# Stage orders from one computed list, replaced by five fixed tables

### What does this kernel compute?

```python
# per batch: x (2048, 512), ctx (77, 1024), 8 heads; feed-forward weights 1408 wide
x = x + tanh(g_xattn) * attention(q=layernorm(x), k, v=split(ctx), masked)
def fp4_quant_dequant(x):          # blocks of 16 along the last axis
    scale = max(abs(xb)) / 6.0
    return nearest_of_grid(abs(xb / scale)) * sign * scale
gate = fp4_linear(layernorm(x), w_gate); up = fp4_linear(layernorm(x), w_up)
h = silu(gate) * up
x = x + tanh(g_ffn) * fp4_linear(h, w_down)     # fp4_linear quantizes input and weight
```

### What does the change do?

The functions that made ORDER and the filler counts are gone. Five tables stand in their place, one for each engine (SYNC, VECTOR, GPSIMD, SCALAR, TENSOR), and each engine walks through its own. They were found by a search over single moves in a model with durations and hand-over times of a trace. Fillers are entries W in TensorE's table, with their count; they sum to 127, beside the 36 that stand ahead of it. The stores of the output become eight entries (OS) at the end of the sync engine's table. The instructions of a stage and the waits in it are the same.

```diff
-PACES, LATENCY, PATIENCE = (900, 2200, 5900, 4900, 200), 280, 100
-URGENT = {'W': -18600, 'G': -10900, ...}
...
-def make_order(tiles):
...
-def kept_warm(order, tiles):
...
+SYNC_STEPS = """
+XD1 WD0 V0 WB0 XD2 WA1 WE0 XD3 WD1 WB1 WA2 WE1 WD2 XD4 WB2 WA3 WE2 XD5 WD3 WB3 WA4 WE3 XD6 WB4 WA5 WD4 WE4
...
+VECTOR_STEPS = """
+LN0 B0 WS0 LN1 SM0 SM1 RS0 RS1 LN2 Y0 WS1 Y1 SM2 Z0 SM3 RS2 WQ0 LN3 RS3 XS0 Y2 WS2 Y3 XQ0 SM4 Z1 SM5 RS4
+WQ1 RS5 LN4 Y4 WS3 Y5 XS1 SM6 Z2 SM7 RS6 WQ2 RS7 WS4 Y6 LN5 Y7 LN6 SM8 XL0 WQ3 SM9 RS8 XQ1 RS9 WS5 Y8 XS2
+Y9 Z3 SM10 Z4 SM11 RS10 XL1 XS3 XQ2 RS11 WS6 XQ3 Y10 LN7 XL2 HM0 SM12 WQ4 Y11 HM1 Z5 XL3 HS0 SM13 RS12 XS4
...
+GPSIMD_STEPS = """
+LP0 LP1 LP2 WU0 XP0 WG0 LP3 XU0 WU1 WL0 XP1 WG1 LP4 XG0 WU2 WL1 XU1 WG2 WU3 LP5 XP2 WG3 WL2 XG1 WL3 XU2
+XP3 LP6 XU3 XG2 WU4 XG3 LP7 XP4 WG4 WU5 HU0 XU4 XP5 HG0 HU1 XG4 XU5 WL4 XG5 HG1 XP6 WG5 WU6 HU2 WL5 XU6
...
+TENSOR_STEPS = """
+QT0 W5 SC0 W1 SC1 W12 PT0 W7 PT1 W2 PV0 QT1 PV1 SC2 W4 SC3 W1 QT2 W8 PT2 W4 PV2 W4 PT3 W4 PV3 SC4 W5 SC5
+W14 PT4 QT3 W2 PV4 PT5 W4 PV5 SC6 W2 SC7 W1 QT4 W15 PT6 W2 XT0 W2 PT7 PV6 W1 PV7 SC8 W2 SC9 W19 PT8 QT5 W3
+PT9 PV8 W1 PV9 SC10 XT1 SC11 W2 GU0 PT10 GU1 PT11 QT6 PV10 XT2 PV11 SC12 XT3 GU2 SC13 GU3 PT12 QT7 GU4
...
+def steps(table):
+    return [(step.rstrip("0123456789"), int(step[len(step.rstrip("0123456789")):])) for step in table.split()]
...
-    ORDER = make_order(T)
-    KEPT = kept_warm(ORDER, T)
-    TURNS = [("K", 0)] + [stage for stage in ORDER if stage[0] in TURN_READ]
+    TURNS = [("K", 0)] + [stage for stage in steps(TENSOR_STEPS) if stage[0] in TURN_TAKEN]
...
-            for stage, n in ORDER:
+            for stage, n in steps(GPSIMD_STEPS):
...
-                keep_warm(KEPT.get((stage, n), 0))
-                if stage == "QT":
+                if stage == "W":
+                    keep_warm(n)
+                elif stage == "QT":
...
```

More of the change, by code:

```diff
@@ L60 @@
 SPLIT = {20, 21, 22}
-PACES, LATENCY, PATIENCE = (900, 2200, 5900, 4900, 200), 280, 100
-URGENT = {'W': -18600, 'G': -10900, 'D': 25100, 'B': -18600, 'S': 2000, 'Z': -11300, 'X': 2900, 'H': 15000, 'A': -77200, 'E': 35200, 'Q': -1400, 'L': 11300, 'Y': 10500, 'P': 32300}
 CODE_ROW, CODE_GAP, TOP_ROW, TOP_GAP = 32, 2, 4, 1
-ISSUE, FIRST_ISSUES = 550, 4200
-ARRIVAL = {"XD": 2300, "V": 2500, "WA": 2700, "WD": 3000, "WB": 2200, "WE": 2700}
 def gapped_size(n, row, gap):
@@ L168, in hT_slots @@
     return slot, after
[L171 to L280, removed]
@@ L284 @@
-TURN_READ = {"QT": "QC", "PT": "PC", "XT": "XL", "HT": "HL"}
-TABLE, TABLE_LOAD = {"EX": "exp", "SI": "silu"}, 1290
-KEEP, KEEP_NS, KEEP_MOST, KEEP_COLS = 0.7, 110, 24, 256
-def make_order(tiles):
[L300 to L342, removed]
-        order.append((start, len(order), s))
-        ready.remove(s)
-        for f in followers[s]:
-            missing[f] -= 1
-            if not missing[f]:
-                ready.append(f)
-    assert len(order) == len(stages)
-    return [s for _, _, s in sorted(order)]
@@ L353, in kept_warm @@
-def kept_warm(order, tiles):
-    stages = stages_of(tiles)
-    free, end, counts = {"SP": FIRST_ISSUES, "PE": 6000}, {}, {}
-    for s in order:
-        engine, ns, before = stages[s]
-        start = max([free.get(engine, 0)] + [end[b] + (LATENCY if stages[b][0] != engine else 60) for b in before])
-        if s[0] == "DN":
-            break
-        if engine == "PE":
-            counts[s] = min(int(KEEP * (start - free["PE"]) / KEEP_NS), KEEP_MOST)
-        free[engine] = start + ns
-        end[s] = free[engine] + ARRIVAL.get(s[0], 0)
-    return counts
+TURN_TAKEN = ("QT", "PT", "XT", "HT")
@@ new lines @@
+KEEP_COLS = 256
+SYNC_STEPS = """
+XD1 WD0 V0 WB0 XD2 WA1 WE0 XD3 WD1 WB1 WA2 WE1 WD2 XD4 WB2 WA3 WE2 XD5 WD3 WB3 WA4 WE3 XD6 WB4 WA5 WD4 WE4
+WD5 WA6 XD7 WD6 WB5 WE5 WB6 WA7 WE6 WD7 WA8 WB7 WE7 WD8 WB8 WA9 WE8 WA10 WB9 WE9 WD9 WA11 WB10 WE10 WA12
+WB11 WD10 WE11 WD11 WA13 WB12 WE12 WD12 WB13 WD13 WA14 WE13 WB14 WD14 WA15 WE14 WA16 WB15 WE15 WD15 WB16
+WD16 WE16 WA17 WB17 WE17 WD17 OS0 OS1 OS2 OS3 OS4 OS5 OS6 OS7
+"""
+VECTOR_STEPS = """
+LN0 B0 WS0 LN1 SM0 SM1 RS0 RS1 LN2 Y0 WS1 Y1 SM2 Z0 SM3 RS2 WQ0 LN3 RS3 XS0 Y2 WS2 Y3 XQ0 SM4 Z1 SM5 RS4
@@ new lines @@
+WQ1 RS5 LN4 Y4 WS3 Y5 XS1 SM6 Z2 SM7 RS6 WQ2 RS7 WS4 Y6 LN5 Y7 LN6 SM8 XL0 WQ3 SM9 RS8 XQ1 RS9 WS5 Y8 XS2
+Y9 Z3 SM10 Z4 SM11 RS10 XL1 XS3 XQ2 RS11 WS6 XQ3 Y10 LN7 XL2 HM0 SM12 WQ4 Y11 HM1 Z5 XL3 HS0 SM13 RS12 XS4
+RS13 HM2 HQ0 HM3 HS1 XQ4 Y12 XS5 HL0 Y13 WQ5 XQ5 SM14 Z6 HQ1 XL4 WS7 HM4 HM5 SM15 XL5 HS2 XS6 RS14 WQ6 HL1
+HQ2 RS15 HM6 HM7 WS8 HS3 Y14 XQ6 HL2 Y15 Z7 HQ3 HM8 HM9 WQ7 DO0 HS4 HM10 WS9 XS7 XL6 HQ4 DO1 XQ7 HL3 WS10
+XL7 HM11 HL4 HM12 WQ8 HS5 HQ5 DO2 HM13 WS11 HS6 HM14 HQ6 WQ9 HL5 HM15 HS7 DO3 HM16 WS12 HQ7 HM17 HS8 WQ10
@@ new lines @@
+HM18 HQ8 HL6 HM19 HL7 DO4 HS9 HM20 WS13 WQ11 HM21 HQ9 HS10 DO5 HQ10 HM22 WQ12 HM23 WS14 HL8 HS11 HM24 HL9
+DO6 HM25 HQ11 HS12 WS15 WQ13 HL10 HQ12 WS16 DO7 WQ14 HM26 HM27 HS13 HL11 WQ15 HQ13 HM28 HM29 DO8 HS14 HM30
+WS17 WQ16 HM31 HS15 DO9 HQ14 HL12 HM32 HM33 HL13 HQ15 DO10 HS16 DO11 HM34 HM35 HQ16 HL14 HS17 HL15 HM36
+HQ17 HM37 HS18 DO12 HQ18 HL16 HL17 HM38 HM39 DO13 WQ17 HS19 HM40 HS20 HQ19 DO14 HL18 HM41 HS21 HM42 DO15
+HQ20 HS22 HQ21 DO16 HM43 HQ22 HL19 HL20 HS23 HM44 DO17 HQ23 HS24 HL21 HM45 HL22 HL23 HQ24 DO18 HS25 HL24
@@ new lines @@
+DO19 HM46 HQ25 HM47 HS26 DO20 HL25 HQ26 DO21 HL26 DO22 DO23
+"""
+GPSIMD_STEPS = """
+LP0 LP1 LP2 WU0 XP0 WG0 LP3 XU0 WU1 WL0 XP1 WG1 LP4 XG0 WU2 WL1 XU1 WG2 WU3 LP5 XP2 WG3 WL2 XG1 WL3 XU2
+XP3 LP6 XU3 XG2 WU4 XG3 LP7 XP4 WG4 WU5 HU0 XU4 XP5 HG0 HU1 XG4 XU5 WL4 XG5 HG1 XP6 WG5 WU6 HU2 WL5 XU6
+HG2 WU7 WG6 HU3 XP7 HG3 XG6 WG7 HU4 WU8 XU7 HG4 XG7 WL6 WL7 HU5 WG8 HG5 WU9 HU6 WL8 HG6 WG9 HU7 WU10 HG7
+HU8 WG10 WU11 HG8 WL9 WL10 HU9 WG11 HG9 HU10 WU12 WL11 WU13 HG10 WG12 HU11 WL12 HG11 HU12 WG13 WU14 WL13
@@ new lines @@
+HG12 WG14 WU15 HU13 WL14 WU16 HG13 WG15 HU14 HG14 HU15 WG16 WU17 WL15 WL16 HG15 HU16 HG16 HU17 HG17 HU18
+HG18 WG17 HU19 HU20 WL17 HG19 HG20 HU21 HU22 HG21 HG22 HU23 HG23 HU24 HG24 HU25 HG25 HU26 HG26
+"""
+SCALAR_STEPS = """
+Q0 QC0 EX0 Q1 EX1 PC0 PC1 QC1 Q2 EX2 WR0 EX3 QC2 PC2 XN0 PC3 Q3 XR0 WC0 EX4 WR1 EX5 PC4 PC5 QC3 XN1 WC1 Q4
+EX6 WR2 EX7 QC4 PC6 PC7 WC2 XH0 XR1 WR3 EX8 Q5 EX9 PC8 WC3 PC9 XN2 QC5 EX10 XH1 XR2 XN3 EX11 Q6 PC10 SI0
+PC11 XR3 QC6 XH2 WR4 SI1 Q7 XH3 EX12 XN4 EX13 SI2 PC12 HR0 SI3 QC7 XR4 WC4 XN5 PC13 HH0 WR5 XR5 XH4 HR1
@@ new lines @@
+SI4 SI5 EX14 XH5 XN6 EX15 WC5 HH1 WR6 HR2 SI6 SI7 PC14 XR6 PC15 HH2 SI8 SI9 HR3 WR7 WC6 SI10 HH3 XN7 XH6
+HR4 WC7 WR8 XR7 XH7 HH4 SI11 SI12 HR5 SI13 WC8 SI14 WR9 HR6 HH5 SI15 SI16 HH6 SI17 HR7 WR10 SI18 WC9 HR8
+HH7 WC10 SI19 WR11 HH8 SI20 SI21 HR9 WC11 WR12 HR10 SI22 SI23 WR13 WC12 SI24 HH9 SI25 HH10 HR11 HH11 WC13
+SI26 HR12 SI27 WR14 WC14 WR15 SI28 HR13 SI29 SI30 SI31 WR16 HH12 WC15 HR14 HH13 SI32 SI33 HR15 WC16 HH14
+SI34 HH15 WR17 SI35 HR16 SI36 HR17 SI37 HR18 HH16 SI38 HH17 SI39 SI40 HH18 HR19 WC17 HR20 SI41 SI42 SI43
@@ new lines @@
+HH19 HR21 HH20 HR22 HH21 SI44 HH22 HR23 SI45 HR24 HH23 SI46 HR25 HH24 SI47 HR26 HH25 HH26
+"""
+TENSOR_STEPS = """
+QT0 W5 SC0 W1 SC1 W12 PT0 W7 PT1 W2 PV0 QT1 PV1 SC2 W4 SC3 W1 QT2 W8 PT2 W4 PV2 W4 PT3 W4 PV3 SC4 W5 SC5
+W14 PT4 QT3 W2 PV4 PT5 W4 PV5 SC6 W2 SC7 W1 QT4 W15 PT6 W2 XT0 W2 PT7 PV6 W1 PV7 SC8 W2 SC9 W19 PT8 QT5 W3
+PT9 PV8 W1 PV9 SC10 XT1 SC11 W2 GU0 PT10 GU1 PT11 QT6 PV10 XT2 PV11 SC12 XT3 GU2 SC13 GU3 PT12 QT7 GU4
+PV12 PT13 HT0 SC14 PV13 XT4 GU5 SC15 XT5 DN0 GU6 HT1 GU7 PT14 GU8 PT15 PV14 HT2 PV15 GU9 DN1 GU10 HT3 DN2
@@ new lines @@
+XT6 GU11 DN3 GU12 XT7 HT4 DN4 GU13 DN5 GU14 DN6 GU15 HT5 GU16 DN7 HT6 GU17 DN8 GU18 HT7 GU19 DN9 GU20 HT8
+GU21 DN10 GU22 DN11 GU23 HT9 GU24 DN12 GU25 HT10 DN13 GU26 DN14 HT11 GU27 DN15 GU28 HT12 GU29 DN16 GU30
+DN17 HT13 GU31 DN18 GU32 DN19 GU33 HT14 DN20 GU34 DN21 GU35 DN22 HT15 DN23 GU36 DN24 GU37 HT16 DN25 GU38
+HT17 DN26 GU39 DN27 GU40 DN28 HT18 GU41 DN29 GU42 DN30 HT19 DN31 GU43 DN32 HT20 DN33 GU44 DN34 HT21 DN35
+HT22 GU45 DN36 HT23 DN37 GU46 DN38 HT24 DN39 GU47 DN40 HT25 DN41 DN42 DN43 HT26 DN44 DN45 DN46 DN47
@@ L614, in _ @@
             load_rows(0)
-            for stage, n in ORDER:
+            for stage, n in steps(SYNC_STEPS):
                 if stage == "XD" and n > 0:
@@ L649, in _ @@
                                        [blocks, each, 2 * outputs])).then_inc(scales_spread[n % 2], 16)
-                if stage == "DO" and SUMS[n][1] == len(PARTS) - 1:
-                    t = 2 * SUMS[n][0] + SUMS[n][2]
-                    sync.wait_ge(out_made, n + 1)
+                if stage == "OS":
+                    number = [m for m, (_, part, _) in enumerate(SUMS) if part == len(PARTS) - 1][n]
+                    t = 2 * SUMS[number][0] + SUMS[number][2]
+                    sync.wait_ge(out_made, number + 1)
                     sync.dma_start(out[t * P:(t + 1) * P, :], x1[:, t, :]).then_inc(out_stored, 16)
@@ L749, in _ @@
                 act.activation(kT[rows, :, half, :], src, ACT.Copy, scale=DH ** -0.5).then_inc(kT_made, 1)
-            for stage, n in ORDER:
```

(10 more changed lines are left out.)

### What does the profiler show before the change?

One profiled execution on the slowest core, in us unless ns is written; L12 is line 12 of the kernel. 1 busy time (PEld: TensorE's weight loads), 2 busy tenths in 40 slices (PEclk: granted clock), 3 DMA queues, 4 the chain that ended last, 5 costly groups with the idle time before them and its releaser, 6 DMA issues.

```text
span 283.9 us, 4499 instructions; the slowest of 8 cores (278.5 to 283.9 us)
## 1 busy us (share of the span) xinstructions
PE 268.3 (94%) x1471; PEld 223.8 (79%) x1471; DVE 193.0 (68%) x505; ACT 131.4 (46%) x268; POOL 195.1 (69%) x188
## 2 busy tenths in 40 slices
PE   7948999897999999999999999999999999999975
PEld 6737778676888888888888888888888888889964
DVE  3556999997979898896856577565572554546732
ACT  2453775783978587434443544343362222122310
POOL 7118779979869978898899698979789222122310
PEclk9995999999999999999999999999999999999999
DMA  6698255173742423034564135534120000010112
GB/s 134 180 247 256 73 188 150 54 215 99 197 150 74 121 76 119 1 111 141 150 186 148 42 104 140 160 75 99 53 70 0 0 2 0 0 39 37 40 74 111
DMA packets 16399, 29.23 MB, mean 103 GB/s; under 512 B 7339, under 2 KB 7595, under 8 KB 16376
## 3 DMA queue, kind: packets, MB, share of 16 engines
q1 hardware_dynamic: 16000, 28.93, 34.8%
q10 hardware_dynamic: 376, 0.01, 0.1%
HBM read 25.75 MB, written 3.18 MB: 102 GB/s over the span
## 4 chain that ended last, share of the span: by engine, by line
PE 75%; DVE 12%; DMA 8%; SPq 1%; issue 1%; POOL 1%; DVEq 0%; POOLq 0%
PE gu L1063 14%; PE gu L1065 14%; PE gu L1064 14%; PE down L1087 7%; PE down L1089 7%; PE down L1088 7%; PE tr L998 6%; DMA w_rows<-w_by_rows 3%; DMA x<-x 3%; PE att L1045 2%; DMA w_spread<-spread 2%; PE att L1032 2%; DVE w_scales L844 2%; DVE columns L870 2%; DVE columns L905 1%
## 5 line engine op out<-in xcount | busy, mean ns | idle before, releaser
L1063 PE MATMUL gu<-wgu_hi,xT_hi 128*128 128x512 f32 (+1 forms) x192 | 73.8, 384 | 0.1
L1065 PE MATMUL gu<-wgu_hi,xT_lo 128*128 128x512 f32 (+1 forms) x192 | 71.7, 373 | 0.0
L1064 PE MATMUL gu<-wgu_lo,xT_hi 128*128 128x512 f32 (+1 forms) x192 | 71.4, 372 | 0.0
L676 POOL TENSOR_TENSOR h<-h,scales 128x512 f32<-128x512 f32 (+2 forms) x27 | 24.4, 903 | 38.5 <-DVE scales L853 38.4
L823 ACT ACTIVATE h<-gu 128x256 f32<-128x256 f32 (+1 forms) x48 | 17.4, 366 | 62.7 <-PE gu L1065 48.0
L960 DVE TENSOR_TENSOR h<-gu,h 128x256 f32<-128x256 f32 (+1 forms) x48 | 18.7, 392 | 38.7 <-ACT h L823 38.5
L1065 PEld LDWEIGHTS gu<-wgu_hi,xT_lo 128*128 128x128 f32 x192 | 36.1, 188 | 6.6
L714 POOL TENSOR_TENSOR w_in<-codes,w_spread 128x1024 f32<-128x1024 f16 (+1 forms) x18 | 40.1, 2230 | 1.4 <-DVE codes L860 1.3
L1063 PEld LDWEIGHTS gu<-wgu_hi,xT_hi 128*128 128x128 f32 x192 | 36.4, 189 | 6.0 <-issue 0.2
L1064 PEld LDWEIGHTS gu<-wgu_lo,xT_hi 128*128 128x128 f32 x192 | 36.2, 189 | 5.8
L709 POOL TENSOR_TENSOR w_in<-w_in,w_spread 128x1024 f32<-128x1024 f32 (+1 forms) x18 | 34.4, 1915 | 8.9 <-DMA w_spread<-spread 8.8
(11 more groups left out here) (88 smaller groups left out, 480.2 us busy)
## 6 DMA issues: line engine op xcount, KB each, us to landing
w_rows<-w_by_rows SPq DMA_DIRECT2D x15, 512.0 KB, 4.3
w_in<-w_by_chunks SPq DMA_DIRECT2D x15, 512.0 KB, 4.3
w_spread<-spread SPq DMA_DIRECT2D x6, 512.0 KB, 5.3
w_spread<-spread SPq DMA_DIRECT2D x10, 256.0 KB, 3.7
x<-x SPq DMA_DIRECT2D x8, 256.0 KB, 5.0
out<-x SPq DMA_DIRECT2D x8, 256.0 KB, 2.0
spread<-w_scales SPq DMA_DIRECT2D x30, 32.0 KB
w_rows<-w_by_rows SPq DMA_DIRECT2D x3, 256.0 KB, 2.7
```

The source lines that it names most:

```text
L676: pool.tensor_tensor(blocks(buf), blocks(src[:, 0:n]), of_blocks(of[:, 0:n // BLOCK]), ALU.mult).then_inc(done, 1)
L1063: pe.matmul(dst, xT_hi[:, t, k, :], hi, start=(k == 0), stop=False)
L1064: pe.matmul(dst, xT_hi[:, t, k, :], lo, start=False, stop=False)
L1065: last = pe.matmul(dst, xT_lo[:, t, k, :], hi, start=False, stop=(k == KD - 1))
```

### How long did it take before?

| what | before |
|---|---|
| median of 3 runs (lowest, highest) | 287.55 us (286.29, 287.95) |
| the profiled execution's own time | 286.06 us |
| its span, slowest core (all cores) | 283.9 us (278.5 to 283.9) |
| TensorE (PE) busy | 268.3 us, 94% |
| GpSimd (POOL) busy | 195.1 us, 69% |
| VectorE (DVE) busy | 193.0 us, 68% |
| ScalarE (ACT) busy | 131.4 us, 46% |
| filler products (L1005) | 219, 31.3 us busy |
| shares of the chain that ended last | PE 75%, DVE 12%, DMA 8%, POOL 1% |

### What happened to the run time?

Faster: a run takes 2.9% less time than it did.

The changed kernel took 278.94 us (median of 4 runs, 277.73 to 280.40), the kernel before 287.69 us beside it: a ratio of 0.971 (95% interval 0.965 to 0.977), faster. Every median in this document leaves out slow executions, in most of which the cores of one die show a lower clock (in one, 319.2 us with four cores at 0.81 to 0.85).

What follows compares the result with a forecast made beforehand. The prediction took GU0's start plus a nearly fixed TensorE remainder as the bound: GU0 6.5 us earlier, less about 1.3 us of small work moved behind it, leaves 5.2, giving about 282.3 us, range 277.0 to 286.5.

Steps and rivals of the forecast that it cites:

- TensorE does nothing but needed work from GU0 on: TensorE from 72.5 us: busy 20.00 of 20 us in the later window, so the end is GU0's start plus a nearly fixed remainder.
- 9.6 us of GpSimd's work and waiting move behind WL3: GpSimd before GU0: WU4 2.14 us, its wait 1.50, three block products about 1.05 each, about three norm steps 0.95 each.
- 62.7: GpSimd's fourth weight piece: with 9.6 us put behind WL3, GpSimd alone could release GU0 near 62.7 us.
- GU0 still follows SC11: TensorE ahead of GU0: SC11, which ran at 68.37 us, still precedes GU0, and its attention hangs on VectorE.
- only some 3 us of VectorE's work are put behind: VectorE, busy 19.08 of 20 us from 40 to 60 us: the table puts only some 3 us behind there.
- GU0 so comes at 66 us: Start of the first gate/up product on TensorE: taken at 66 us, 6.5 us earlier.
- about 1.3 us of small TensorE work moves behind GU0: TensorE after GU0: PT10, QT6 and XT2 move behind it, about 1.3 us, leaving 5.2 of the gain.
- The other side: TensorE waits at third group's weights and down products, then lowered clock: about 289.5 us; slower by over 0.5% had chance 0.09.
- the fillers only fill waiting: TensorE's fillers: they fall by about 56, which only fill waiting.

### Why was the prediction right in direction and short in size?

The main cause: the first gate/up product, GU0, for which nearly all later TensorE work queues, starts at 58.8 us in place of 72.5 on the slowest core, because the new tables put, on GpSimd, VectorE and TensorE at once, what GU0 and the attention ahead of it need before what they don't. GU0 needs WL3, GpSimd's low half of the fourth weight piece. Two runs show it from either side, both in the changed kernel with one later stall mended (274.45 us). With GpSimd's put-off work (four products of rows and of the fifth weight piece, two small norm steps) back ahead of WL3, GU0 came at 71.1 us in place of 59.2 and the time went to 287.77 us, the old time. With VectorE's first stages alone put back, GU0 came at 69.7 and the time went to 283.54.

Point by point:

- That TensorE does nothing but needed work from GU0 on, so that the end is GU0 plus a nearly fixed rest: held. The rest was 211.4 to 211.5 us on all eight cores before, though GU0 lay between 67.1 and 72.5 us; with the later stall mended it was 212.1 to 213.2 in the new order.
- That 9.6 us of GpSimd's work and waiting move behind WL3: held, but it was not all. From the start of WU0, GpSimd's first product with a weight piece, to the end of WL3 it took 50.0 us before (22.36 to 72.35) and 39.4 after (19.12 to 58.53): 10.6 less. WU0 itself started 3.2 us earlier, which was not in the sum, so WL3 ended at 58.5, not at 62.7.
- That GU0 still follows SC11 (the twelfth scores of the attention), that only some 3 us of VectorE's work are put behind, and that GU0 so comes at 66 us: this step failed in size. GU0 came at 58.8. The amount of work was right (VectorE was busy 40.1 us from the third scores, SC2, to SC11 before, 37.0 after), but the waits were not counted. Of the 13.7 us, 3.5 lie ahead of SC2 (22.60 to 19.10), 2.9 between SC2 and SC4 (12.3 to 9.4), 4.3 between SC4 and SC11 (33.5 to 29.2) and 3.0 between SC11 and GU0 (4.1 to 1.1). The rows of the kernel before, core 0:

```profile
18.35 1.22 DVE L844 TENSOR_REDUCE w_scales<-w_rows 128x64 f32<-128x1024 f32 x1 [2.48 <-DMA w_rows<-w_by_rows]
...
21.02 0.69 DVE L870 BATCH_NORM_STATS2 columns<-x 128x6 f32<-128x512 f32 x1 [0.61 <-DMA x<-x]
```

```profile
24.39 1.06 ACT L736 ACTIVATE codes<-w_in 128x1024 f16<-128x1024 bf16 x1 [6.15 <-POOL w_in L709]
```

```profile
22.60 0.59 PE L1029 MATMUL att<-wd_hi 33*128 33x308 f32 x1 [3.68 <-DVE x L922]
...
66.53 0.75 PE L998 MATMUL tr<-ident,xn 128*128 128x128 f32 x4 [1.61 <-POOL xn L676]
...
72.19 0.55 PE L998 MATMUL tr<-ident,sp 128*128 128x128 f32 x3 [0.17 <-DVE sp L916]
```

```profile
22.60:29.20 6.60, 6.60 (x30) 5.43 (x30) 3.89 (x11) 2.64 (x7) 6.24 (x9) 0.53 0.81 246
```

In the first two stretches VectorE stood for early transfers at WS1 (scales of a weight piece, 2.48 us) and LN3 (norm of a later tile, 0.61) with the first tile's row sums (RS1) and output sum (Y0) ready behind them, and ScalarE stood 6.15 us at WR0 (codes of a weight piece) with PC1 (the copy of the transposed scores) behind it; TensorE stood 3.68 us before SC2 and then had a clock of 0.53 until 29.2 us. In the third, XT2 (transposes of a tile's rows) waited 1.61 us for a product that GpSimd did behind WU4, its product with the fifth weight piece; the rest of this stretch goes with VectorE's work in it, 30.7 us before and 27.9 after, which no run put back. In the last, PT10 (transposes of the attention) and its fillers stood ahead of GU0; put back alone they cost 3.1 us. WL3 too ended only 0.13 us ahead of GU0 there, so that both held it.

- That about 1.3 us of small TensorE work moves behind GU0: too much by half where nothing else stood in the way. With the later stall mended, the rest grew by 0.7 us on six cores. In the changed kernel itself it grew by 1.7 to 2.0 us on four cores and by 6.9 on the slowest.
- The other side, that TensorE arrives early at weights, waits, gives the lead back and runs on at a lowered clock: this happened, at one place, on four cores at length. WL14, the low half of a later weight piece, stood behind WU15, which waited 3.97 us for its load; on the slowest core TensorE stood 2.99 us and ran at 0.50 from 192 to 198. With the stages of piece 15 put behind those that TensorE waited for, the time was 274.45 us: the stall cost 4.5 us.
- So the time came within the range in part by luck, through two misses of opposite sign: a lead twice as large as forecast (13.7 against 6.5) and a larger give-back (6.9 against 1.3, slowest core of the profiled execution).
- That the fillers only fill waiting: held where it was tried; with 19 of them back ahead of PT10, PT10 still waited for VectorE.

The parts do not add up, as the engines reach GU0 together. WL3 ahead of GpSimd's WU4 and a product of rows, alone in the kernel before, brought 2 us. RS1 and Y0 ahead of WS1 and LN3 on VectorE, alone, brought nothing (288.55 us): ScalarE still held PC1 behind WR0, which waited 4.65 us on core 0, and GpSimd stood up to 3.6 us for the next spread factors, so that WL3 ended at 71.4 to 73.1 us. In the new order putting these stages of VectorE back, and another tile's norm ahead of the first row sums besides, cost 9.1 us. ScalarE did not pass a waiting stage: with VectorE's move alone PC1's input was ready at 19.5 us and PC1 started at 23.09, behind WR0. The Trainium skill says on its page "Perfetto Trace Analysis" (Per-instruction lifecycle, Tensor Engine Instruction) that VectorE, ScalarE and GpSimd are strict first-in-first-out queues; the trace agrees, with those two times.

On the clock, the slowest core of the changed kernel shows 0.50 from 192 to 198 us behind the wait, and 1.00 from 180 to 189 and from 198 to 204. The page "TensorE: Matmul & The Clock Gate" of the Trainium skill (Part 1) names two states of the clock gate, 1.2 and 2.4 GHz; these windows agree, 0.50 being the lower.

Not separated: the order of the early transfers and ScalarE's. In the new tables the stores and spreads of the first factors (WB0, WE0) come earlier, WU0 starts 3.2 us earlier on the slowest core, and PC1 stands ahead of WR0; no run put these back alone. The runs that put GpSimd's and VectorE's moves back are also not the old orders to the letter.

### What carries over to other kernels?

Where engines work through fixed orders, look for each wait on a transfer and ask what stands behind it that was ready: that stage, not the waiting one, is what the order costs. Change the order on all the engines that meet at a point, since a move on one alone turns into the next engine's wait; and read every core, as the early waits differ: in the old order TensorE stood 3.68 us ahead of the third scores on the slowest core and 0.48 on the fastest. After the lead is won, read TensorE's waits again: an earlier arrival found one late load, which a small reorder removed.

### What was not expected of the hardware?

A short stand of TensorE can cost more than itself, and its length does not tell the price. In the changed kernel a stand of 2.99 us at 189 us was followed by 6 us at half clock, in which products came 0.43 us apart in place of 0.23; stands of 3.26 and 3.66 us on two other cores were followed by a mean clock of 0.76 and 0.72 from 192 to 198, and one of 1.99 us by 1.00. The times from GU0 to the end were 218.3, 217.0, 217.5 and 215.0 us, against 212.1 to 213.2 with the stall mended. With VectorE's first stages put back, stands of 1.38 and 3.33 us before 22 us were followed by a clock of 0.54 until 32 us, and that core was the slowest, though its stands together were the shortest of all eight. And the start of the old order differed between cores, which all run the same program: GU0 lay between 67.1 and 72.5 us, in the new order between 57.8 and 59.5.
